# Graph attention on one core: the transpose of x permutes 64-token blocks, and residual loads and stores become 128-row tiles

**Profiler page.** One profiled execution on the slowest core, in us unless ns is written; L12 is line 12 of the kernel. 1 busy time (PEld: TensorE's weight loads), 2 busy tenths in 40 slices (PEclk: granted clock), 3 DMA queues, 4 the chain that ended last, 5 costly groups with the idle time before them and its releaser, 6 DMA issues.

```text
span 535.8 us, 9414 instructions
## 1 busy us (share of the span) xinstructions
PE 521.9 (97%) x3183; PEld 414.6 (77%) x3183; DVE 332.1 (62%) x850; ACT 300.1 (56%) x703; POOL 121.6 (23%) x116
## 2 busy tenths in 40 slices
PE   8999999999999999999999999999999999999991
PEld 7987887878787887878777887878778787877770
DVE  4633666656656675666666675665666675755773
ACT  4542353656565664755565564755466565638653
POOL 0031212121321303131221312131131212302031
PEclk9999999999999999999999999999999999999997
DMA  8793507094663919294481919375491929305446
GB/s 304 113 193 52 50 11 68 1 137 101 79 157 38 162 35 157 78 123 112 66 169 25 171 39 157 78 110 125 54 180 17 162 58 147 90 1 118 100 117 138
DMA packets 154039, 54.81 MB, mean 102 GB/s; under 512 B 135588, under 2 KB 135588, under 8 KB 154020
## 3 DMA queue, kind: packets, MB, share of 16 engines
q1 hardware_dynamic: 153856, 54.54, 58.0%
q10 hardware_dynamic: 164, 0.03, 0.0%
HBM read 37.78 MB, written 16.78 MB: 102 GB/s over the span
## 4 chain that ended last, share of the span: by engine, by line
PE 92%; SPq 2%; DMA 2%; DVE 1%; ACT 0%; issue 0%; POOL 0%; ACTq 0%; DVEq 0%
PE ring L1026 72%; PE p_bank L1045 11%; PE o_bank L1071 6%; SPq L280 2%; DMA x_in<-in_x_dram 2%; PE ring L961 2%; PE p_bank L967 1%; DVE xt_raw L675 1%; DVE x_res L774 0%; PE o_bank L1148 0%; PE ring L1071 0%; PE p_bank L929 0%; PE p_bank L1071 0%; PE o_bank L929 0%; POOL rstd L367 0%
## 5 line engine op out<-in xcount | busy, mean ns | idle before, releaser
L358 POOL TENSOR_TENSOR xt_lo<-xt_raw,xt_hi 128x512 fp32r<-128x512 f32 x64 | 82.7, 1305 | 276.5 <-ACT xt_hi L453 276.5
L1026 PE MATMUL ring<-xt_hi,tri_hi 128*128 128x512 f32 x320 | 124.7, 390 | 1.2 <-DVE y L698 1.2
L1026 PE MATMUL ring<-xt_hi,tri_lo 128*128 128x512 f32 x320 | 124.5, 389 | 0.0
L1026 PE MATMUL ring<-xt_lo,tri_hi 128*128 128x512 f32 x320 | 124.5, 389 | 0.0
L1026 PE MATMUL ring<-wvo_hi,xt_hi 128*128 128x512 f32 x256 | 101.9, 398 | 0.0
L1026 PE MATMUL ring<-wvo_hi,xt_lo 128*128 128x512 f32 x256 | 99.8, 390 | 0.0
L1026 PE MATMUL ring<-wvo_lo,xt_hi 128*128 128x512 f32 x256 | 99.7, 389 | 0.0
L462 ACT COPY y<-ring 128x512 f32<-128x512 f32 x80 | 46.3, 581 | 73.7 <-PE ring L1026 73.6
L1026 PEld LDWEIGHTS ring<-xt_hi,tri_hi 128*128 128x128 f32 x320 | 60.1, 188 | 14.9 <-DVE y L698 1.7
L1026 PEld LDWEIGHTS ring<-xt_hi,tri_lo 128*128 128x128 f32 x320 | 60.1, 188 | 12.5
L1026 PEld LDWEIGHTS ring<-xt_lo,tri_hi 128*128 128x128 f32 x320 | 60.1, 188 | 12.4
(11 more groups left out here) (106 smaller groups left out, 561.7 us busy)
## 6 DMA issues: line engine op xcount, KB each, us to landing
x_in<-in_x_dram SPq DMA_DIRECT2D x64, 256.0 KB, 5.8
x_res<-in_x_dram SPq DMA_DIRECT2D x64, 256.0 KB, 4.5
out_dram<-x_res SPq DMA_DIRECT2D x128, 128.0 KB, 2.4
x_res<-in_L_gnn_W_lang_dram SPq DMA_DIRECT2D x4, 256.0 KB, 3.5
x_in<-in_L_gnn_W_O_dram SPq DMA_DIRECT2D x4, 256.0 KB, 4.9
x_res<-in_L_gnn_W_grav_dram SPq DMA_DIRECT2D x4, 256.0 KB, 5.6
xt_raw<-in_L_gnn_W_V_dram SPq DMA_DIRECT2D x4, 256.0 KB, 6.3
mask<-in_adj_dram ACTq DMA_DIRECT2D x2, 16.0 KB, 5.6
```

Source lines behind the costliest of these rows:

```text
L358: nc.gpsimd.tensor_tensor(xt_lo[parity][:, c, :], xt_raw[parity][:, c, :], xt_hi[parity][:, c, :], ALU.subtract).then_inc(xt_lo_done, 1)
L1026: done = nc.tensor.matmul(dst[:], lhs_t, rhs, start=m == 0, stop=m == len(terms) - 1)
```

**Starting point.**

- median of 3 runs: 537.21 us (536.48 to 537.39)
- profiled execution, its own time: 537.74 us
- its span: 535.8 us
- granted TensorE clock, mean: 0.994
- PE busy: 521.9 us (97%)
- DVE busy: 332.1 us (62%)
- ACT busy: 300.1 us (56%)
- POOL busy: 121.6 us (23%)
- DMA: 54.81 MB, mean 102 GB/s
- transpose of x on VectorE (L675), x64: 41.3 us, mean 685 ns
- stores (L291), x128, 128 KB each: median 2.4 us from issue to landing
- residual loads (L286), x64, 256 KB each: median 4.5 us from issue to landing

**Task.**

```python
z_l = einsum('bnd,ed->bne', h, W_lang); z_g = einsum('bnd,ed->bne', h, W_grav); v = einsum('bnd,ed->bne', h, W_V)
zn  = z_l / max(norm(z_l), EPS)
A_l = max(einsum('bnd,bmd->bnm', zn, zn), 0) * not_eye
d2  = max(sq + sq^T - 2 * einsum('bnd,bmd->bnm', z_g, z_g), 0)        # sq = sum(z_g * z_g)
A_g = exp(-d2 / (2 sigma^2)) * not_eye
K   = w_l * row_stochastic(A_l * adj) + (1 - w_l) * row_stochastic(A_g * adj)
out = einsum('bnd,ed->bne', einsum('bnm,bmd->bnd', K, v), W_O)
x   = layernorm(x + out)                                              # no gain, no bias
```

**Patch.** The transpose of a group's x now writes each 64-token block to another place: within each half of a group, the four blocks (h, a) go to positions (a, h). The tile of u and the banks that TensorE writes stay the same in the code, but an output tile then holds two neighbouring graphs, 128 whole consecutive rows. So the residual of a group is one DMA of 1 MB in place of four of 256 KB, and each output tile one store of 256 KB in place of two of 128 KB. The counts that semaphores are compared with change along.

```diff
-    x_t = x.rearrange("(g r a h) n d -> g r a n h d", r=PAIRS, a=2, h=2)
-    out_t = out.rearrange("(g r a h) n d -> g r a h n d", r=PAIRS, a=2, h=2)
+    x_t = x.rearrange("b n d -> (b n) d").rearrange("(g t p) d -> g p t d", t=T, p=P)
+    out_t = out.rearrange("b n d -> (b n) d").rearrange("(g t p) d -> g p t d", t=T, p=P)
...
-            return 2 * PAIRS * DMA * ((g - parity) // 2 + 1)
+            return DMA // 2 * (g - parity) + DMA
...
             def load_residual(g):
-                for r in range(PAIRS):
-                    for a in range(2):
-                        sp.dma_start(x_res[g % 2][a * N:(a + 1) * N, 2 * r:2 * r + 2, :], x_t[g, r, a]
-                                     ).then_inc(x_res_loaded[g % 2], DMA)
+                sp.dma_start(x_res[g % 2][:], x_t[g]).then_inc(x_res_loaded[g % 2], DMA)
 
             def store_tile(g, t):
-                for a in range(2):
-                    sp.dma_start(out_t[g, t // 2, a, t % 2], x_res[g % 2][a * N:(a + 1) * N, t, :]).then_inc(stored, DMA)
+                sp.dma_start(out_t[g, :, t, :], x_res[g % 2][:, t, :]).then_inc(stored, DMA)
...
-                    sp.wait_ge(stored, 2 * DMA * T * (i - 1))
+                    sp.wait_ge(stored, DMA * T * (i - 1))
...
-            sp.wait_ge(stored, 2 * DMA * T * G)
+            sp.wait_ge(stored, DMA * T * G)
...
-                nc.vector.transpose(xt_raw[g_parity][:, c, :], x_in[:, c, :]).then_inc(xt_turned, 1)
+                nc.vector.transpose(xt_raw[g_parity][:, c, :].rearrange("p (r a h n) -> p r h a n", r=PAIRS, a=2, h=2),
+                                    x_in[:, c, :].rearrange("p (r h a n) -> p r h a n", r=PAIRS, a=2, h=2)
+                                    ).then_inc(xt_turned, 1)
```

**After the run.**

| | before | after |
|---|---|---|
| median of 5 runs, us | 536.86 (536.39 to 537.39) | 533.77 (533.68 to 534.01) |
| profiled span, us | 535.8 | 532.1 |
| TensorE's first inner products begin, us | 52.62 | 51.01 |
| TensorE's last work ends, us | 523.84 | 522.23 |
| from there to the end of the span, us | 11.96 | 9.87 |

The account below looks back on a forecast made before the run. The prediction took TensorE to bound the steady part, with sure gains only at the two ends: 537.2 - 1.1 (start) - 1.1 (end) = 535.0 us, range 533.2 to 537.4.

Parts of the forecast that it names:

- the steady part: From 44.8 to 523.8 us, TensorE bounds the chain, about 30.4 us a group; fewer issues there are off the path.
- The start: Before group 1: residuals take about 5.4 instead of 9.1 us, x_in lands earlier, TensorE's 1.2 us wait goes; 1.1 us off.
- The end: After the last normalize: three store issues follow the second tile, not six; last starts 1.8 us earlier; 1.1 us off.
- a slower landing of larger stores: Last stores: a 256 KB transfer may land in 3.4 us rather than 2.4, giving back 1.0; part of that expected.
- The transpose: VectorE's transpose of x, written in 64-column runs, keeps its 0.625 to 0.69 us.
- the sign of the whole: Faster 0.72, within 0.2% 0.15, slower 0.13; strongest contrary case: transpose twice as long, 545 us in all.

**Why the prediction was right, and which of its terms were too small.**

The main cause of the measured 3.1 us (536.86 to 533.77): DMAs of whole 128-partition tiles in place of halves of 64 neighbouring partitions act at the two places where the single DMA queue is on the path. At the start they move the residuals ahead of the next input faster, and at the end they let the queue issue the last stores sooner. With the loads put back to halves alone, the time from the first input's issue to TensorE's first inner products went from 34.97 back to 36.50 us; with the stores put back alone, the time behind TensorE's last matmul went from 9.87 to 11.92 us. The two add up to 3.6 us, of the 3.7 by which the two profiled spans differ.

**Nothing is won or lost in the steady part.** The prediction said that TensorE bounds it and that fewer issues there are off the path. That was right: from the first inner products to the last matmul TensorE took 471.22 us before and after, and 471.21 or 471.22 in every variant.

**The start: right in mechanism, too small.** The prediction took off 1.1 us, because the 2 MB of residuals would run near the 386 to 400 GB/s of the weight loads, not at 224 to 232, and so let the input of group 1 land before TensorE needs it. They ran at 374 to 392 GB/s, VectorE could start on that input 4.4 us earlier (39.10 in place of 43.48), and the wait is gone. Only the wait counts, not the 4.4 us, as TensorE has other work until then. The prediction valued it at 1.1, and it was worth 1.53 us: TensorE's wait is counted as 1.23, but by the start times of its matmuls (0.227 us apart before it, one at 43.21, the next at 44.83) it lost 1.39, and the nine after it took 2.19 us where 2.04 is the usual. That the residuals ahead are the cause, and not another part of the change, was shown by the kernel before with only the residual of group 1 issued behind its input: 535.62 us where 537.00 was measured beside it, and the same 1.5 us off the start. The Trainium skill, "SBUF — State Buffer", section "Door 1: The DMA port swizzle", says that partitions 0 to 63 reach 8 of 16 ports, with an asymptote of about 218 GB/s, and all 128 reach 16, with 436. The trace has 220 to 232 GB/s for the halves, 1 to 6% above that figure, and 374 to 392 for whole tiles, below the other. By that page's formula every second partition also reaches all 16 ports; four loads a group of that kind, over 64 partitions each, had 283 to 332 GB/s here, between the two, and enough to end the wait.

**The end: right in direction, about half its size.** The prediction took off 1.8 us for fewer issues, gave some of it back for a slower landing of larger stores, and kept 1.1; measured were 2.09. Two numbers of that sum were off. It priced the issue of a whole-tile store at 0.62 us, from loads of 128 rows that lay two to a partition over 64 partitions; over 128 partitions it takes 0.43 to 0.45, and the last follows the one before by 0.47, so that the last issue came 2.23 us earlier and not 1.8. And it gave back some 0.7 us for landing; from the last issue to the end of the span only 0.14 more went by (2.82 to 2.96).

**What makes the end shorter is mainly the issue.** The prediction reasoned by issues, and the runs bear it out; a theory formed after the result, that the spread over partitions would shorten the end with as many stores, fell. With as many stores as before, but each over every second partition, issues stayed 0.64 us apart, the time behind TensorE's last matmul was 11.66 us against 11.96, and the DMA engines stood partly idle between the last stores. With as many stores, but each over 128 partitions and half the columns, issues came 0.49 us apart and that time was 10.60: of the 1.36 us gained, 0.74 lie in the issues and 0.6 in the last store, which took 2.2 us from its issue to the end of the span in place of 2.8. With whole tiles, half as many stores, it was 9.87. So the rate does play a part: the same 128 KB are through sooner over 128 partitions, and twice the bytes take about as long as half of them took over 64, which is why almost nothing had to be given back. The last issue now starts 0.39 us after the last normalize ends, where it started 2.62 us after it.

**The transpose.** The forecast that the permuted write costs nothing, on which the sign of the whole depended, held: 670 ns median in both kernels, 668 to 712 in all.

The two gains were forecast at 2.2 us in sum, where 3.1 were measured in the medians and 3.7 in the two profiled spans. Both were sized too small, so no error of one hid that of the other. The 0.6 between these two is noise of single executions: the profiled one of the kernel before took 537.74 us, 0.9 above the median, and that of the kernel after 533.99, 0.2 above. One source of such noise shows in the profiles. TensorE's very first part varies by itself: the weight product behind which the first input is issued ends at anything from 14.81 to 16.12 us in the seven profiles, with no tie to the shape of loads or stores (16.12 before, 16.04 after, 16.11 with stores in columns). It explains only 0.08 us of the difference between the two profiles here; what makes it vary was not tried.

**What to carry to other kernels.**

Where one engine is busy for 97%, look at the two ends of the span for the rest: a wait of 1.2 us ahead of the steady part and 12 us behind the last matmul were where DMA shapes could act here, and they gave 3.6 us in the profiles, 3.1 in the medians. Choose the layout so that tiles are stored and loaded over all 128 partitions, if need be by permuting blocks in a write that happens anyway; here that write cost the same. A cheaper way to the start's part is to look at what is ahead of the urgent load in its queue and move it behind: here that alone gave 1.5 us at the start, 1.4 in the medians (537.00 to 535.62), with three lines moved.

**What the runs showed of the hardware that was not expected.**

- A DMA over 64 partitions took longer to issue than one over 128: 0.60 us for 128 KB stores over 64 partitions, neighbouring or every second one alike, 0.61 to 0.62 us for 256 KB loads over 64 partitions with two rows in each, 0.43 to 0.45 us for 256 KB or 128 KB stores over 128 partitions, and 0.37 to 0.39 us for a load of 1 MB over 128 partitions with four rows in each. So it is neither the bytes nor the count of rows that makes an issue long here. Why was not tried.
- A stream transpose (128x512, float32) with its output in permuted 64-column runs took the same 670 ns as one with a plain output.
- A 256 KB store over 128 partitions lands in as little as 2.0 us, where one of 128 KB over 64 neighbouring partitions takes 2.2 to 2.3 at least; over all stores its median is longer, 3.5 us against 2.4. Stores of 128 KB over every second partition had a median of 2.1.
